# First attention of a twelve-stage kernel: the weighted sum of values as a band matrix for TensorE, through DRAM, in place of a product on VectorE for each offset

**Trace summary.** One profiled execution on the slowest core, in us unless ns is written; L12 is line 12 of the kernel. 1 busy time (PEld: TensorE's weight loads), 2 busy tenths in 40 slices (PEclk: granted clock), 3 DMA queues, 4 the chain that ended last, 5 costly groups with the idle time before them and its releaser, 6 DMA issues. The chain is left out here.

```text
span 3619.3 us, 60121 instructions
## 1 busy us (share of the span) xinstructions
PE 3169.1 (88%) x23469; PEld 1637.2 (45%) x23509; DVE 2591.5 (72%) x5604; ACT 1834.8 (51%) x3336; POOL 987.1 (27%) x843
## 2 busy tenths in 40 slices
PE   4679876798988999999889998989899799898899
PEld 3212223565652222222256665657677223232677
DVE  8787869887758999999487774463534788884433
ACT  2232222577756777777667773313222257677221
POOL 0345643668630000000196670000300311211100
PEclk9889978899997999999999998989899689999899
DMA  1000000211106000000021110000300500000100
GB/s 51 9 1 1 0 0 12 68 31 36 32 14 211 1 1 1 1 1 1 4 78 29 34 29 29 2 26 1 94 1 1 174 1 30 33 1 1 45 1 12
DMA packets 72849, 99.76 MB, mean 28 GB/s; under 512 B 11748, under 2 KB 51688, under 8 KB 72360
## 3 DMA queue, kind: packets, MB, share of 16 engines
q1 hardware_dynamic: 72568, 95.92, 9.0%
HBM read 62.81 MB, written 19.45 MB: 23 GB/s over the span
## 5 line engine op out<-in xcount | busy, mean ns | idle before, releaser
L1963 ACT ACTIVATE AR<-ps 128x1024 f32<-128x1024 f32 (+2 forms) x756 | 717.8, 995 | 287.3 <-PE ps L1864 218.9
L2046 DVE TENSOR_REDUCE AR<-ps 128x1 f32<-128x512 f32 x1296 | 808.9, 683 | 48.9 <-PE ps L1833 48.2
L1864 PE MATMUL ps<-AR 32*128 32x512 bf16 (+3 forms) x4992 | 532.0, 374 | 10.2 <-ACT AR L1963 6.2
L1833 PE MATMUL ps<-AR 32*128 32x512 bf16 (+3 forms) x1664 | 478.1, 395 | 46.6 <-DVE AR L2046 14.2
L1881 PE MATMUL ps<-AR 128*32 128x512 f32 (+3 forms) x3328 | 435.7, 596 | 4.1 <-ACT AR L1968 3.6
L2614 DVE SCALAR_TENSOR_TENSOR X<-ps,AR,X 128x128 f32<-128x128 f32 x512 | 143.6, 344 | 345.6 <-PE ps L2455 345.3
L2455 PEld LDWEIGHTS ps<-AR 128*128 128x128 f32 x3072 | 362.9, 192 | 60.4 <-issue 47.5
L1833 PEld LDWEIGHTS ps<-AR 32*128 32x128 bf16 x1664 | 119.8, 92 | 551.6 <-DVE AR L2046 412.1
L2455 PE MATMUL ps<-AR 128*128 128x128 f32 x3072 | 363.1, 275 | 0.0
L2430 PE MATMUL ps<-XT,AR 128*128 128x512 f32 x672 | 307.7, 594 | 0.1
L210 POOL TENSOR_TENSOR rs<-rs,halves 128x4 f32<-128x4 f32 x48 | 49.5, 1031 | 822.2 <-DVE rs L202 822.1
(11 more groups left out here) (323 smaller groups left out, 5465.9 us busy)
## 6 DMA issues: line engine op xcount, KB each, us to landing
AR<-AR SPq DMA_DIRECT2D x124, 128.0 KB, 2.3
AR<-in_c_rot SPq DMA_DIRECT2D x64, 128.0 KB, 2.2
AR<-in_L3f_w SPq DMA_DIRECT2D x30, 256.0 KB, 5.4
rows_KA<-AR SPq DMA_DIRECT2D x32, 128.0 KB, 2.4
AR<-scr_bias SPq DMA_DIRECT2D x32, 128.0 KB, 3.2
AR<-in_L2f_w SPq DMA_DIRECT2D x30, 128.0 KB, 2.9
AR<-rows_KC SPq DMA_DIRECT2D x7, 512.0 KB, 6.6
rows_QA<-AR SPq DMA_DIRECT2D x24, 128.0 KB, 2.4
```

The lines of the kernel that those rows point to most:

```text
L1833: e.matmul(g.bank[b][:, 0:w], QA[rows, q, 128 * i:128 * i + 128], KA[rows, q, 512 * first:512 * first + w], start=way != "kept", stop=True ...
L1864: t = e.matmul(g.bank[h][:, lo:512], K[32 * h:32 * h + 32, q, 128 * kt:128 * kt + 128], Q[32 * h:32 * h + 32, q, queries], start=y == 0, s ...
L1963: e.activation(dst[:, :, lo:512], src[:, :, lo:512], ACT.Exp, scale=self.scale).then_inc(*s.up("exp" if u else "left", k, i, *((1,) if u e ...
L2046: e.tensor_reduce(o, g.bank[b][:, 0:w], AXX, ALU.max).then_inc(*s.up("reduced", k, n, h, st, kc))
```

**Timings so far.**

| what | value |
|---|---|
| time, median of 3 runs | 3620.96 us (3615.15 to 3623.59) |
| the profiled execution | 3621.11 us, span 3619.3 us |
| busy in the span | PE 3169.1 us (88%), DVE 2591.5 us (72%), ACT 1834.8 us (51%), POOL 987.1 us (27%) |
| granted TensorE clock, mean | 0.926 of full speed |
| one stretch inside the attention, 200 to 300 us | PE 81.61, DVE 85.69, ACT 29.83, POOL 50.68 us busy; clock 0.89 |
| another, 500 to 560 us | PE 50.43, DVE 38.86, ACT 14.32, POOL 44.08 us busy; clock 0.91 |

**Task.**

```python
_OFFSETS = list(range(41)) + [128, 48, 192]
B, T, C = x.shape                      # 1, 2048, 128; 16 heads of 8 channels
q, k, v = jnp.split(x @ w_qkv, 3, axis=-1)
...
idx = jnp.arange(T)[:, None] - deltas[None, :]
valid = idx >= 0
k_g = k[:, :, jnp.maximum(idx, 0)]
v_g = v[:, :, jnp.maximum(idx, 0)]
scores = jnp.einsum('bhtd,bhtjd->bhtj', q, k_g * (1.0 + scale_embed)) / math.sqrt(HD)
scores = scores + pos_bias.T[None, :, None, :]
scores = jnp.where(valid[None, None], scores, jnp.finfo(scores.dtype).min)
attn = jax.nn.softmax(scores, axis=-1)
out = jnp.einsum('bhtj,bhtjd->bhtd', attn, v_g) * if_gain[None, :, None, None]
out = out.transpose(0, 2, 1, 3).reshape(B, T, C) @ w_out
```

**Patch.** The weights of a tile of 128 tokens are written into rows of 1800 numbers, one row for each token, with 112 places for each head: the 41 near offsets beside each other, offset 48 in place 48, zeros elsewhere. The row goes to DRAM at a pitch of 1800 and comes back at a pitch of 1799, so that each token's row is shifted by one against the row before it, and 64 tokens by 112 keys are a band matrix for each head. TensorE turns it and multiplies it by values that stand with tokens on partitions. Offsets 128 and 192 are done apart on GpSimd. Spread, drop, the bf16 parts and the products with values go; all score products are on VectorE. Tokens run backwards inside the stage.

```diff
...
-    SCORE_LAG, VALUE_LAG, NPR, NPV = 4, 8, 11, 12
+
+    SCORE_LAG, NPR, FAR, ROW, KEYS = 4, 11, (41, 43), 1800, 112
...
-        self.S8 = ar.f32(6, 512)
-        self.SM = ar.f32(4, NJ, 16)
+        self.S8 = ar.f32(2, 6, 512)
...
-        self.EP = ar.bf16(4, NJ, 3, 16)
...
+        self.WP = ar.f32(2, self.ROW)
+        self.PB = ar.f32(3, 16, self.KEYS)
+        self.PT = ar.f32(2, 2048)
+        self.V = ar.f32(32 * 128 + 32)
+        self.WF = ar.f32(4, 2, 16)
...
+        self.U = ar.f32(2, 4, 128)
+        self.OT = ar.f32(2, 512)
...
+        at = []
+        for c in range(4):
+            at += [(c + (i + 0.5) / (2 * NJ), x) for i, x in enumerate(self.scores(c))]
+            at += [(0.1 + 0.1 * b, ("project", 0, 0, b)) for b in range(8) if not c]
+            for i in range(4):
+                soft = c + 1.02 + 0.15 * i
+                at += [(soft, ("lift", c, i, 4 * c + i)), (soft + 0.05, ("exp", c, i, 4 * c + i)),
+                       (soft + 0.12, ("norm", c, i, 4 * c + i))]
+                far = soft + 0.67
+                at += [(far + 0.02 * y, ("turn", c, y, 4 * c + i)) for y in range(4)]
+                at += [(far + 0.1, ("value", c, i, 4 * c + i)), (far + 0.13, ("taken", c, i, 4 * c + i)),
+                       (far + 0.16, ("through", c, i, 4 * c + i))]
+            at += [(far + (0.36 if c == 2 else 0.18), ("close", c, 0, 0))]
+        self.plan = [x for _, x in sorted(at, key=lambda y: y[0])]
...
-    def softmax(self, c):
-        out = []
-        for i in range(5):
...
-    def values(self, c):
-        out = []
-        for j in range(NJ + self.VALUE_LAG):
...
     def by_pool(self, n):
 
-        return n % self.NPR % 4 == 3
+        return False
...
+        for x in range(14):
+            self.store(e, s, x)
+            if x < 13:
+                self.load(e, s, x)
+        self.load(e, s, 13)
+        self.store(e, s, 14)
+        self.store(e, s, 15)
+        self.load(e, s, 14)
+        self.load(e, s, 15)
+
+    def store(self, e, s, x):
+        k, half = self.k, 64 * self.ROW
+        to = self.g.band[x % 3]
+        e.wait_ge(*s.at("weighted", k, x))
+        if x >= 3:
+            e.wait_ge(*s.at("d_loaded%d" % (4 + x % 3), k, "band", x - 3, 1))
+        for b in range(2):
+            e.dma_start(to[half * b:half * b + half].rearrange("(p n) -> p n", p=64),
+                        self.WP[64 * b:64 * b + 64, x % 2, :]).then_inc(*s.up("d_loaded%d" % (2 * (x % 2) + b), k, "band", x, by=16))
+
+    def load(self, e, s, x):
+        k, n = self.k, 16 * self.KEYS
+        if x >= 3:
+            e.wait_ge(*s.at("p_turned", k, x - 3, 3))
+        for b in range(2):
+            o = 64 * b * self.ROW
+            e.wait_ge(*s.at("d_loaded%d" % (2 * (x % 2) + b), k, "band", x))
+            e.dma_start(self.PB[64 * b:64 * b + 64, x % 3].rearrange("p h m -> p (h m)"),
+                        self.g.band[x % 3][o:o + 64 * (self.ROW - 1)].rearrange("(p n) -> p n", p=64)[:, 0:n]).then_inc(
+                            *s.up("d_loaded%d" % (4 + x % 3), k, "band", x, b, by=16))
...
-            for j in range(3):
+            for j in range(2):
...
         for what, c, j, n in self.plan:
+            if what == "project":
+                if n > 3:
+                    e.wait_ge(*s.at("v", k, n - 4))
+                for y in range(4):
+                    o = 64 * (4 * n + y)
+                    m = min(128, 2048 - o)
+                    t = e.matmul(g.bank[4 + n % 4][0:m, 128 * y:128 * y + 128], g.XT[:, o:o + m], self.W[:, 256:384],
+                                 start=True, stop=True)
+                t.then_inc(*s.up("projected", k, n))
...
             if what == "lift":
-                v = g.ps[:, 1024:1024 + 704]
                 if j == 0:
                     e.wait_ge(*s.at("s8", k, c, 5))
...
                 for gr in range(6):
-                    t = e.transpose(v[:, 128 * gr:min(704, 128 * gr + 128)],
...
+                    m = min(8, NJ - 8 * gr)
+                    for b in range(2):
+                        v = g.bank[2 + b].rearrange("p (h r) -> p h r", r=64)[:, :, 8 * gr:8 * gr + m]
+                        t = e.matmul(v, self.S8[0:16 * m, c % 2, gr, 384 - 128 * j:512 - 128 * j],
+                                     g.ident[0:16 * m, 0:16 * m].rearrange("p (r h) -> p h r", h=16)[:, 8 * b:8 * b + 8, :],
+                                     start=True, stop=True)
+                t.then_inc(*s.up("s8_turned", k, n))
+            if what == "turn":
+                y = 4 * n + j
+                if j == 0:
+                    e.wait_ge(*s.at("d_loaded%d" % (4 + n % 3), k, "band", n, 1))
+                if y > 1:
+                    e.wait_ge(*s.at("et", k, (y - 2) // 4, (y - 2) % 4))
                 else:
-                    e.wait_ge(*s.at("third", k, c, 3))
-                    e.wait_ge(*(s.at("added", k, c - 2) if c > 1 else s.at("et", k, 0, 21) if c else s.at("v", k, 3, 2)))
-                for i in range(4):
-                    t = e.transpose(v[:, 128 * i:128 * i + 128], self.EP[:, i, 2 * j:2 * j + 2, :, :].rearrange(flat), g.identb[:, :])
-                t.then_inc(*s.up("dropped", k, c, j))
...
-                e.matmul(g.bank[b], self.sel[:, j % 2, :], self.ET[:, c % 2, j // 2, :],
-                         start=True, stop=True).then_inc(*s.up("spread", k, c, j))
+                    e.wait_ge(*s.at("v", k, 7))
+                for h in range(4):
+                    t = e.matmul(g.bank[4 + y % 2][0:self.KEYS, 128 * h:128 * h + 128], self.PB[:, n % 3, 4 * j + h, :], g.anti,
+                                 start=True, stop=True)
+                t.then_inc(*s.up("p_turned", k, n, j))
+            if what == "value":
+                e.wait_ge(*s.at("et", k, n, 3))
+                if n:
+                    e.wait_ge(*s.at("paired", k, n))
+                    e.wait_ge(*s.at("ot", k, n - 1))
+                else:
+                    e.wait_ge(*s.at("v_cleared", k))
+                for gr in range(4):
+                    e.matmul(g.bank[6][:, 128 * gr:128 * gr + 128], self.U[:, n % 2, gr, :], g.anti,
+                             start=gr == 0, stop=False, skip_group_check=True)
+                for gr in range(4):
+                    for b in range(2):
+                        o = 128 * (2 * (15 - n) + 1 - b)
+                        for a in range(4):
+                            h = 4 * gr + a
+                            t = e.matmul(g.bank[6][32 * a:32 * a + 32, 128 * gr + 64 * b:128 * gr + 64 * b + 64],
+                                         self.V[0:self.KEYS, o + 8 * h:o + 8 * h + 32],
+                                         self.PT[0:self.KEYS, n % 2, 128 * h + 64 * b:128 * h + 64 * b + 64],
+                                         start=False, stop=gr == 3 and b == 1, skip_group_check=True)
...
             if what == "through":
-                e.wait_ge(*s.at("paired", k, c, j))
-                if j == 1 and c:
-                    e.wait_ge(*s.at("yt", k, c - 1))
-                e.matmul(g.bank[7], self.W[:, 384:512], self.PV[j % self.NPV - 1], start=j == 1, stop=j == NJ - 1,
...
+                e.wait_ge(*s.at("ot", k, n))
+                if n == 0:
+                    e.wait_ge(*s.at("d_w2", k, 3))
+                elif j == 0:
+                    e.wait_ge(*s.at("added", k, c - 1))
+                for gr in range(4):
+                    t = e.matmul(g.bank[7][:, 128 * j:128 * j + 128], self.OT[:, n % 2, 128 * gr:128 * gr + 128],
+                                 self.WO[:, gr, :], start=gr == 0, stop=gr == 3)
+                t.then_inc(*s.up("through", k, n))
...
+                    e.wait_ge(*s.at("s8_turned", k, 4 * c - 5))
+                e.activation(self.S8[0:rows, c % 2, gr, :], g.bank[gr % 2][0:rows, :], ACT.Copy).then_inc(*s.up("s8", k, c, gr))
             if what == "exp":
-                e.wait_ge(*s.at("below", k, c, j))
-                e.activation(self.SM[:, j, :, :], self.SM[:, j, :, :], ACT.Exp).then_inc(*s.up("exp", k, c, j))
-            if what == "norm":
-                e.wait_ge(*s.at("share", k, c, j))
-                if c and j == 0:
-                    e.wait_ge(*s.at("dropped", k, c - 1, 21))
...
+            if what == "turn":
+                e.wait_ge(*s.at("p_turned", k, n, j))
+                if j == 0 and n > 1:
+                    e.wait_ge(*s.at("valued", k, n - 2))
+                e.activation(self.PT[0:self.KEYS, n % 2, chunk(j)], g.bank[4 + (4 * n + j) % 2][0:self.KEYS, :],
+                             ACT.Copy).then_inc(*s.up("et", k, n, j))
+            if what == "taken":
+                e.wait_ge(*s.at("valued", k, n))
+                if n > 1:
+                    e.wait_ge(*s.at("through", k, n - 2))
+                e.activation(self.OT[:, n % 2, :], g.bank[6], ACT.Copy).then_inc(*s.up("ot", k, n))
...
     def vector(self, e, s):
...
-        for c in range(4):
-            e.wait_ge(*s.at("qkv", k, c, 2))
```

(203 more changed lines are left out.)

124 lines of the change are left out of this document (30 added, 94 removed).

**After the run.** The edit saved 3.8% of the run time.

The kernel after takes 3483.57 us (median of 4 runs, 3477.45 to 3485.04) against 3620.57 us before: ratio 0.962, 95% interval 0.9603 to 0.9637, or 137 us less. The profiled execution has a span of 3483.2 us.

The account below looks back on a forecast made before the run. TensorE was taken to limit the middle chunks; attention summed as 19 opening, 35 first scores, 60, 75 and 75 for chunks, 80 tail: 344 us, 118 less than 462, so 3621 becomes 3503 us, range 3455 to 3560.

Parts of the forecast that it names:

- VectorE set the old pace: Old attention: VectorE paces it while scores are made, 0.6 to 1 us per score product or product with values; TensorE waits.
- TensorE would be the limit of the middle chunks: Middle chunks of the new attention: TensorE, not VectorE, sets the pace, at some 75 us each.
- The sum for TensorE: New attention: turns 60, lifts 38, band products 61, far turns, through and projections 45, gathers 105: about 310 us.
- the 60 ns: Band products on TensorE: 1024 instructions of 64 columns, estimated at 60 ns each, 61 us.
- the turns: Turns of the band on TensorE: 512 instructions at 118 ns, the back-to-back time for 128 columns, need 60 us.
- narrower, so cheaper: Lifts on TensorE: 384 instructions, narrower than the 128-column ones at 118 ns, need 38 us.
- Five stretches: New attention: 19 us opening plus 35 for first chunk's scores, then 60, 75 and 75 for the next, 80 for the tail.
- The tail: End of the new attention: softmax, a round trip of each tile and the last bands take 80 us.
- the step that counted it in: Transfers of the band: about 10 us per tile each round, hidden except in the tail, where they count.
- Score products no longer beside GpSimd: VectorE's score products: with GpSimd nearly idle and contiguous rows, the 963 ns should shrink, to 0.65 or about 0.7 us.
- VectorE's whole work: VectorE in the new attention: 115 us for products, 85 for softmax, 20 for the rest, 220 us.
- The danger: Some 2,300 small fp32 TensorE instructions at 190 ns, weight loads unhidden: stage 80 us longer, 3700 us; chance of slower 0.04.

**Why the prediction was right, and where its terms were off.**

**The main cause.** The forecast was 3503 us, 118 us faster, by taking the way from softmax weights to the output off VectorE; 3483.57 us came, 137 us faster. With that way left out of both kernels they took 3406.68 and 3388.79 us: the old way (bf16 parts, turning, 176 spreads, 176 products with values at 684 ns, pair sums, output product) cost 214 us, the new one (band through DRAM, turn, band products) costs 95. That is 119 of the 137 us. The other 18 lie in scores and softmax. Reductions over rows that now lie beside each other (886 ns where 1340 were needed, 32 of them) have the right size for most of them, but were not changed alone, and without values TensorE waited 21.3 us for GpSimd's score products in the old kernel.

**What the old way cost was in part waiting.** Over the whole attention TensorE was busy 361.61 of 462.4 us before and 299.63 of 325.2 us after: 62 us less work and 75 us less idle time. The forecast said that VectorE set the old pace while TensorE waited. That is half of it: VectorE was busy 360.81 us, as much as TensorE; its products with values waited 52.0 us for spreads, and the spreads 42.8 us for those products. The granted clock was 0.87 over the stage before and 0.93 after; how much of the 137 us that is, no run separates. Nor does a run tell how much of the 214 us each link of the old way cost.

**That TensorE would be the limit of the middle chunks, at some 75 us each, was right.** They take 73.5 and 73.3 us, with TensorE busy 70.58 and 71.10 us of them and VectorE 47.30 and 45.76. With 43.9 us of work added on TensorE alone the kernel took 44.3 us more.

**The sum for TensorE, 310 us, came out (299.6 us) because its misses cancelled, which is luck.** The band products were put at 60 ns for each of 1024 entries of the trace, 61 us in all, with no row behind the 60 ns; they took 17.6 us, 17 ns each. That step took each as a span of its own. Four heads' products write to four different groups of 32 partitions of PSUM, and they run side by side: written to one group, the same instructions took 61.5 us, 60 ns each, so the 60 ns was the right price of one and the wrong price of four. The Trainium skill's page "TensorE: Matmul & The Clock Gate", section "Why this matters for your kernels", says to put each small output at its own 32 partitions so that the products run at once, and has 2.38 times for three tiles; here four gave 61.5 / 17.6 = 3.5 times.

Against that, the turns took 71.1 us (60 forecast), the lifts 56.0 (38) and the gathers 78.6 + 40.7 = 119.3 (105). These are sums by group; the ends of a group overlap the next group, so that all groups add up to 322 us where TensorE was busy 299.6. The step that failed for the lifts, which move 64 columns against weights of 128, was "narrower, so cheaper". Two sets of 24 lift entries, and the stretch of the first (its granted clock is the third number from the end):

```profile
257.92 5.52 PE L634 MATMUL ps<-C,AR 128*128 128x64 f32 x24
...
381.28 2.94 PE L634 MATMUL ps<-C,AR 128*128 128x64 f32 x24
```

```profile
257.90:263.50 5.60, 5.60 (x29) 5.40 (x32) 4.33 (x9) 1.19 (x2) 1.00 (x2) 0.50 0.11 24
```

At the full granted clock 24 lifts take 2.94 us, 122 ns each, as much as the 119 ns of a turn that moves 128 columns (24 in 2.85 us). Three of the 16 sets fell into stretches granted 0.50 of the clock and took 5.52 us, which is most of how the mean becomes 146 ns. The weight loads of the lifts alone were busy 53.1 of the 56.0 us. The Trainium skill's page "TensorE: Matmul & The Clock Gate", section "LDWEIGHTS (loading the stationary operand)", says that a load's time goes by the number of weight columns; here a load of 128 columns lasted 192 ns in the median and one of 32 columns 110 ns, so it grows with them, by less than in proportion. The lifts have also become another operation. Before they were transposes, and 96 of them were busy 18.8 us:

```profile
L596 PE MATMUL ps<-C,AR 128*128 128x128 f32 x96 | 18.8, 325 | 14.2 <-DVE AR L711 12.5 <-ACT AR L653 1.8
```

Now they are 192 products, with two entries each: 37 us more work for the engine that bounds the stage. That the loads set the price of a lift is likely, not shown: a lift also reads its moving operand with steps of 16 numbers, and no run changed either alone.

**Five stretches, three of them off.** The opening with the first chunk's scores took 43 us (54 forecast), the first mixed chunk 71 (60), the two steady ones 73.5 and 73.3 (75 each), the tail 64.4 (80). The first two misses cancel, again by luck. So nearly all of the 19 us by which the forecast was too slow are the tail's.

**The tail was forecast too long by the price of the band products.** The forecast put softmax, a round trip of each tile and the last bands into 80 us. Without stores and loads the kernel took 3480.62 us, 3 us less and within the spread, and its tail 64.5 us: the trip exposes nothing there, so the step that counted it in was wrong. With the band products in one column group, at the forecast's own 60 ns, the tail took 82.9 us. So the 80 us were about right for the price assumed, and the 18.5 us between are what running them side by side gives in the tail. A steady chunk took 82.7 us at that price; the forecast of 75 came near the measured 73.5 because turns, lifts and gathers cost more than their terms. The tail has no gathers.

The trip is hidden since the weights of the last tile are written by 405.9 us, while TensorE turns bands of earlier tiles until about 425 us, and one tile's work on TensorE covers most of its trip of some 10 us. The timeline of the tail of after shows one tile (start us, us, engine, line):

```profile
412.15 2.85 PE L647 MATMUL ps<-C,AR 128*112 128x128 f32 x24
415.69 1.16 PE L658 MATMUL ps<-C,AR 128*128 128x128 f32 x8 [0.69 <-ACT AR L704]
416.78 1.10 PE L665 MATMUL ps<-AR 112*32 112x64 f32 x64
417.81 1.13 PE L647 MATMUL ps<-C,AR 128*112 128x128 f32 x8
418.77 1.06 PE L677 MATMUL ps<-AR 128*128 128x128 f32 x8
419.67 2.85 PE L647 MATMUL ps<-C,AR 128*112 128x128 f32 x24
```

A tile goes by in 7.5 us, and the only wait is 0.69 us for ScalarE's copy (L704), none for a DMA.

**Score products no longer beside GpSimd: right in size, without effect.** The forecast had them at about 650 to 700 ns; their mean fell from 963 to 697 ns. VectorE's whole work was put at 220 us and was 206.35. But all score products on VectorE in the old kernel gave 3620.2 us, the same as before, and two of eleven back on GpSimd in the new one gave 3482.64 us, the same as after. In the old kernel GpSimd's pair additions keep them at 837 ns; in the new one VectorE has time to spare.

**The danger, that each small product costs 190 ns for an unhidden weight load, did not come.** By busy time over count the turns took 139 ns, the lifts 146 ns, the band products 17 ns. Single loads of 128 columns did last 192 ns in the median, but they overlap the products and each other.

**What to carry to other kernels.**

Price small matrix products by which 32 partitions of PSUM they write and by how many weight columns they have, and not only by the columns they move: of two products with 64 moving columns one cost 122 ns with 128 weight columns, the other 60 ns with 32, and 17 ns where four ran side by side. A mean over a stage mixes levels of the granted clock, so read the price in a stretch at the full clock and see how much of the stage has less.

A round trip through DRAM that shifts each row by one is a cheap way to make a band matrix if the plan has a tile's worth of other work ahead of each use: 64 transfers of about 450 KB, 28.7 MB, went out and back in this stage without a wait that could be measured.

When two engines wait for each other in turns, as before, ask what the chain between them costs. Shifting two of eleven score products between GpSimd and VectorE, beside the chain, gave nothing; leaving out the whole way from weights to output gave 214 us, and a way that costs 95 took its place. Before you explain a miss in a stretch, look whether a run that changed one price also moved that stretch: here the tail's miss looked like the transfers and was the band products.

**What the runs showed of the hardware that was not expected.**

A reduction of 704 fp32 numbers for each partition takes 886 ns when its elements are adjacent and 1340 ns when they stand 16 numbers apart, for the same count. The Trainium skill's page "SBUF — State Buffer", section "Door 1: The DMA port swizzle", says that full rate needs at least two accesses to a line of 16 bytes. Elements 64 bytes apart have one; the two times agree with it in direction.

One product of GpSimd in the old kernel, at 141.94 us, lasted 10.56 us. VectorE made 15 score products in a row meanwhile, from 142.44 to 151.56 us, and the GpSimd product ended 0.94 us after the last of them; the median of such products is 1.4 us. VectorE's own products ranged from 674 to 2004 ns, with a median of 683 to 693 ns, so that most of them ran undisturbed and the mean of 963 ns came from the rest. The engines lengthen each other's instructions, and GpSimd can be held for many of VectorE's: in the new kernel VectorE's products went from a mean of 697 to 819 ns when 32 of them moved back to GpSimd.
